# Gated delta-rule layer with an FP4 feed-forward part: k transposed once, smaller z and o, feed-forward by batch row

## The edit

The TensorE step `kt`, which transposed k for the state update, is gone. When `sumsq` has transposed k of the next tile into PSUM, ScalarE first copies it into kT, a ring of six slots of four heads, and then squares it in place. A new GpSimd step `kt` scales the slot by the last column of E; `ds` reads the slot. z (zs) and o (oo) keep one batch row in place of two, so `z` and `qs` of a row wait until the row before has been read. The layer norms, the quantisation of x, and the store work one batch row at a time. All five lists of ORDER are new, with other banks; of them only those of GpSimd and of the DMA queue are shown here.

```diff
+KT_RING = 6
...
-        unit.0.1 unit.1.0 unit.1.1 quant_x.4-1 quant_h.0.4-1 ff.0 sel.0+1 quant_h.1.4-1 ff.1 ecc.0+1 sel.1+1 sel.2+1
-        rstd.1-1 ecc.1+1 unit.0.0+1 nk+1 rstd.0 sel.3+1 ecc.2+1 ecc.3+1""",
+        rstd.0.1-1 quant_x.0.4-1 quant_h.0.4-1 quant_x.1.4-1 ff.0 kt.1.0 sel.0+1 kt.1.1 quant_h.1.4-1 rstd.1.0-1 sel.1+1
+        sel.2+1 ecc.0+1 ecc.1+1 ecc.2+1 sel.3+1 ff.1 nk+1 unit.0.0+1 rstd.0.0 ecc.3+1 rstd.1.1-1 kt.0.0+1 unit.0.1+1
+        kt.0.1+1 unit.1.0+1 unit.1.1+1""",
...
-        wl.0+1 wl.1+1 wl.2 wl.3 wl.4 wl.5 wl.6 wl.7 wl.8 wl.9 gout+1 gin.0+1 gin.1+1 gin.2+1 gin.3+1 store-1 load+2""",
+        wl.0+1 wl.1+1 wl.2 wl.3 wl.4 wl.5 wl.6 wl.7 wl.8 wl.9 gout+1 gin.0+1 gin.1+1 gin.2+1 gin.3+1 store.0-1 store.1-1
+        load+2""",
...
-        zs = sb("zs", [P, NB, H, D])
+        zs = sb("zs", [P, H, D])
...
-        ks = sb("ks", [P, H, P])
+        kT = sb("kT", [P, KT_RING, G, P])
         vt = sb("vt", [P, H, P])
-        oo = sb("oo", [P, NB, H, P])
+        oo = sb("oo", [P, H, P])
...
-        ln_step = tally("ln_step", 2 * (2 * NB + 1))
-        rstd_ready = tally("rstd_ready", 2)
+        ln_step = [tally(f"ln_step{n}", 3 * NB) for n in range(2)]
+        rstd_ready = [tally(f"rstd_ready{n}", NB) for n in range(2)]
         x1_ready = tally("x1_ready", NB)
-        quant = tally("quant", 10 * (1 + NB))
+        quant = tally("quant", 20 * NB)
         out_ready = tally("out_ready", NB)
-        stored = tally("stored", 16)
+        stored = [tally(f"stored{b}", 16) for b in range(NB)]
...
+        def kt_slot(t, g):
+
+            return kT[:, (NB * NG * t + g) % KT_RING]
+
+        def kt_before(t, g):
+
+            n = NB * NG * t + g - KT_RING
+            return n // (NB * NG), n % (NB * NG) // NG, n % NG
...
-            part = at[-1]
-            n, src, cols = ((0, x1[:, :, :].rearrange("p b c -> p (b c)"), NB * C) if kind == "quant_x" else
-                            (at[0] + 1, hh[:, 0:I], I))
+            half, part = at
+            n, src, cols = (2 * half, x1[:, half, :], C) if kind == "quant_x" else (2 * half + 1, hh[:, 0:I], I)
             step, behind = chain(eng, hold, *quant.at(t, 10 * n + min(2 * part, 7)))
-            quantise(behind, step, src, qy[:, 0:cols], qm[:, 0:cols], amax, cols, src if n else qy[:, 0:cols], part)
+            quantise(behind, step, src, qy[:, 0:cols], qm[:, 0:cols], amax, cols, qy[:, 0:cols] if kind == "quant_x" else src, part)
...
                 elif kind == "store":
-                    hold.wait_ge(*out_ready.at(t, NB))
-                    sp.dma_start(outr[t], x1[:, :, :]).then_inc(stored.sem, 16)
+                    b, = at
+                    hold.wait_ge(*out_ready.at(t, b + 1))
+                    sp.dma_start(outr[t, :, b, :], x1[:, b, :]).then_inc(stored[b].sem, 16)
...
-                    for x in ("kk", "kq", "kt"):
+                    for x in ("kk", "kq"):
                         hold.wait_ge(*empty(t - 1, x, g // NG, g % NG))
+                    hold.wait_ge(*kt_scaled.at(t - 1, g + 1))
...
-                elif kind == "kt":
-                    hold.wait_ge(*silu_done.at(t, H))
-                    for h in heads:
-                        last = pe.transpose(ps[:, col(h)], qk[:, par, H + h, b, :], ident)
...
-                    hold.wait_ge(*empty(t, "kt", b, rest[0]))
+                    hold.wait_ge(*kt_scaled.at(t, b * NG + rest[0] + 1))
                     for h in heads:
-                        last = pe.matmul(ps[:, col(h)], ks[:, h, :], yy[:, h, :], start=True, stop=True)
+                        last = pe.matmul(ps[:, col(h)], kt_slot(t, b * NG + rest[0])[:, h - heads[0], :], yy[:, h, :], start=True, stop=True)
...
-                    hold.wait_ge(*quant.at(t, 10))
+                    hold.wait_ge(*quant.at(t, 20 * b + 10))
                     for k in range(CB):
-                        c = b * C + k * P
+                        c = k * P
...
+                    if s >= 2:
+                        g = b * NG + s - 2
+                        hold.wait_ge(*full(kt_before(t, g)[0], "ds", *kt_before(t, g)[1:]))
+                        copy(kt_slot(t, g), ps[:, :].rearrange("p (h c) -> p h c", h=G)).then_inc(kt_copied.sem, 1)
+                        hold.wait_ge(*kt_copied.at(t, (s - 2) * NB + b + 1))
...
-                    hold.wait_ge(*gated.at(t - 1, H * b + G * (n + 1)))
+                    t0, b0 = half_before(t, b)
+                    hold.wait_ge(*gated.at(t0, H * b0 + G * (n + 1)))
                     hold.wait_ge(*full(t, kind, b, n))
-                    ins = act.activation(zs[:, b, n * G:(n + 1) * G, :], ps[:, :].rearrange("p (h d) -> p h d", h=G), ACT.Silu)
+                    ins = act.activation(zs[:, n * G:(n + 1) * G, :], ps[:, :].rearrange("p (h d) -> p h d", h=G), ACT.Silu)
...
-                    hold.wait_ge(*full(t - 1, "hT", b, rest[0]))
+                    hold.wait_ge(*full(t0, "hT", b0, rest[0]))
...
+                elif kind == "kt":
+
+                    b, n = at
+                    g = b * NG + n
+                    k = kt_slot(t, g)
+                    hold.wait_ge(*empty(t, "sumsq", n + 2, b))
+                    hold.wait_ge(*Ec_ready.at(t, g + 1))
+                    pool.tensor_tensor(k, k, E[:, g * G:(g + 1) * G, P - 1:P].broadcast_to([P, G, P]), ALU.mult).then_inc(kt_scaled.sem, 1)
...
-                if kind == "kt":
-
-                    hold.wait_ge(*Ec_ready.at(t, b * NG + rest[0] + 1))
-                    hold.wait_ge(*full(t0, "ds", b0, rest[0]))
-                    ins = dve.tensor_tensor(ks[:, hs, :], four, E[:, u0:u0 + G, P - 1:P].broadcast_to([P, G, P]), ALU.mult)
-                elif kind == "kk":
...
-            def layer_norm(t, src, n):
-                first = n * (2 * NB + 1)
-                for b in range(NB):
-                    dve.bn_stats(stats[:, b, :], src[:, b, :]).then_inc(ln_step.sem, 1)
-                hold.wait_ge(*ln_step.at(t, first + NB))
-                for b in range(NB):
-                    dve.bn_aggr(mv[:, b, :], stats[:, b, :]).then_inc(ln_step.sem, 1)
-                hold.wait_ge(*ln_step.at(t, first + 2 * NB))
-                dve.tensor_scalar(var[:, :], mv[:, :, 1], LN_EPS, None, ALU.add).then_inc(ln_step.sem, 1)
+            def layer_norm(t, src, n, b):
+                dve.bn_stats(stats[:, b, :], src[:, b, :]).then_inc(ln_step[n].sem, 1)
+                hold.wait_ge(*ln_step[n].at(t, 3 * b + 1))
+                dve.bn_aggr(mv[:, b, :], stats[:, b, :]).then_inc(ln_step[n].sem, 1)
+                hold.wait_ge(*ln_step[n].at(t, 3 * b + 2))
+                dve.tensor_scalar(var[:, b:b + 1], mv[:, b, 1:2], LN_EPS, None, ALU.add).then_inc(ln_step[n].sem, 1)
 
             def stage_c(t, kind, at):
+                b = at[0]
                 if kind == "ln":
-                    hold.wait_ge(*empty(t, "proj", NB - 1))
-                    layer_norm(t, x1pre, 0)
+                    hold.wait_ge(*empty(t, "proj", b))
+                    layer_norm(t, x1pre, 0, b)
```

More of the change, by code:

```diff
@@ L91 @@
-        conv.17+1@7 wt.4+1@5 qs.1.1@1 ks.1.1@4 ds.0.1@6 X64.1@2 hT.0.0@0 kt.1.1@3 conv.18+1@4 kq.1.0@7 hT.0.1@1
-        sumsq.2.0+1@0 conv.19+1@2 y.1.0@5 kq.1.1@7 proj.0@6 conv.20+1@3 wt.5+1@1 y.1.1@1 wt.6+1@1 conv.21+1@0 o.1.0@4
-        sumsq.2.1+1@5 o.1.1@7""",
-    "ACT": """
[L95 to L102, removed]
@@ L103 @@
-    "DVE": """
[L104 to L115, removed]
@@ new lines @@
+        ds.1.0-1@1 conv.20@7 conv.21@3 hq.1.1-2@6 kk.0.0@5 wt.4@2 z.1.1-1@0 kk.0.1@1 down.1-2@4 conv.22@3 wt.5@7
+        hT.1.0-1@1 ds.1.1-1@2 hT.1.1-1@0 kk.1.0@1 proj.1-1@4 kk.1.1@0 z.0.0@6 wt.6@4 conv.23@2 qs.0.0@6 xT+1@1 ks.0.0@7
+        conv.0+1@0 ba+1@4 P.2@5 conv.1+1@1 z.0.1@4 XX.2@3 conv.2+1@2 wt.7@6 kq.0.0@1 conv.3+1@4 vt.0.0@5 P.4@0
+        conv.4+1@1 conv.5+1@5 conv.6+1@6 XX.4@3 conv.7+1@4 xq.0-1@2 conv.8+1@7 P.8@0 gate.0.0-1@2 conv.9+1@5 vt.0.1@3
+        XX.8@0 qs.0.1@6 conv.10+1@4 conv.11+1@2 P.16@1 gate.0.1-1@6 wt.8@6 up.0.0-1@3 XX.16@5 up.0.1-1@0 wt.9@1 P32@7
@@ new lines @@
+        ks.0.1@1 conv.12+1@6 gsum+1@5 X32.0@2 X32.1@4 wt.10@0 kq.0.1@1 sumsq.0.0+1@7 P64.0@0 conv.13+1@1 wt.11@2 P64.1@3
+        X64.0@0 conv.14+1@5 X64.1@4 conv.15+1@3 y.0.0@0 y.0.1@2 ks.1.0@6 vt.1.0@1 conv.16+1@7 o.0.0@0 vt.1.1@5 o.0.1@3
+        wt.0+1@0 sumsq.0.1+1@1 xq.1-1@4 kq.1.0@2 hq.0.0-1@3 z.1.0@5 conv.17+1@6 gate.1.0-1@0 sumsq.1.0+1@2 up.1.0-1@4
+        wt.1+1@4 hq.0.1-1@3 wt.2+1@3 up.1.1-1@6 sumsq.1.1+1@2 kq.1.1@3 gate.1.1-1@0 sumsq.2.0+1@2 ds.0.0@4 hT.0.0@1
+        conv.18+1@0 wt.3+1@4 ds.0.1@5 down.0-1@6 sumsq.2.1+1@7 conv.19+1@1 hT.0.1@4 ks.1.1@2 sumsq.3.0+1@6 qs.1.0@3
@@ new lines @@
+        qs.1.1@7 y.1.0@5 proj.0@2 y.1.1@6 sumsq.3.1+1@2 o.1.0@5 o.1.1@7 hq.1.0-1@3""",
+    "ACT": """
+        z.1.1-1 conv.22 silu.9 hT.1.0-1 hT.1.1-1 silu.10 z.0.0 conv.23 xT+1 conv.0+1 gexp+1 conv.1+1 silu.11 z.0.1 XX.2
+        silu.0+1 qs.0.0 conv.2+1 conv.3+1 vt.0.0 conv.4+1 conv.5+1 conv.6+1 silu.1+1 XX.4 conv.7+1 conv.8+1 xq.0-1
```

(95 more changed lines are left out.)

## The computation

```python
qkvz = x @ W_qkvz; b_, a_ = x @ W_ba                 # q, k, v, z of 8 heads x 128
q, k, v = silu(causal_conv4([q, k, v]))
beta = sigmoid(b_); g = -exp(A_log) * softplus(a_ + dt_bias)
q, k = l2norm(q) * 128 ** -0.5, l2norm(k)
# for each chunk of tokens, one head; g is a running sum inside the chunk
tri  = tril((k * beta) @ k.T * decay, -1);  Tm = inverse(I + tri)
v_n  = Tm @ (v * beta) - Tm @ (k * beta * exp(g)) @ S
out  = (q * exp(g)) @ S + tril(q @ k.T * decay) @ v_n
S    = S * exp(g_last) + (k * exp(g_last - g)).T @ v_n
h = norm_weight * rmsnorm(out) * silu(z)
x = layernorm(x + h @ W_out)
ffn = fp4(silu(fp4(x) @ fp4(w_gate).T) * (fp4(x) @ fp4(w_up).T)) @ fp4(w_down).T
x = layernorm(x + ffn)
```

## The kernel as it stood

| | before |
|---|---|
| time, median of 3 (lowest to highest) | 3876.94 us (3875.76 to 3878.03) |
| time of the profiled execution | 3862.39 us |
| span of the profiled execution | 3860.7 us |
| granted clock of TensorE, mean, as a share of full speed | 0.974 |
| span by 32 tiles | 120.6 us |
| chain of work that ended last: TensorE | 86% |
| chain of work that ended last: issue | 7% |

### One profiled run, no edit

One profiled execution on the slowest core, in us unless ns is written; L12 is line 12 of the kernel. 1 busy time (PEld: TensorE's weight loads), 2 busy tenths in 40 slices (PEclk: granted clock), 3 DMA queues, 4 the chain that ended last, 5 costly groups with the idle time before them and its releaser, 6 DMA issues.

```text
span 3860.7 us, 133056 instructions
## 1 busy us (share of the span) xinstructions
PE 3530.8 (91%) x57164; PEld 2957.7 (77%) x57164; DVE 2846.8 (74%) x7252; ACT 2428.7 (63%) x7233; POOL 1012.8 (26%) x845
## 2 busy tenths in 40 slices
PE   4899999999999999999999998999999999999986
PEld 3677887777887777887777877778877778887775
DVE  7777777777877777877777766777777778777764
ACT  3566666666676665666656666666666666666652
POOL 0123231232322222331223222222312232322322
PEclk7899999999999999999999999999999999999998
DMA  3000000000000000000000000000000000000000
GB/s 95 12 11 19 18 18 14 13 19 13 18 18 13 19 13 13 18 18 14 13 13 18 18 13 15 13 17 18 18 14 13 13 19 18 18 14 18 14 11 6
DMA packets 52534, 67.08 MB, mean 17 GB/s; under 512 B 7656, under 2 KB 35176, under 8 KB 51944
## 3 DMA queue, kind: packets, MB, share of 16 engines
q1 hardware_dynamic: 51944, 58.56, 5.0%
HBM read 49.90 MB, written 8.65 MB: 15 GB/s over the span
## 4 chain that ended last, share of the span: by engine, by line
PE 86%; issue 7%; DVE 4%; POOL 1%; ACT 0%; DMA 0%; SPq 0%; POOLq 0%; DVEq 0%; ACTq 0%
PE bank L495 18%; PE bank L641 8%; PE bank L598 6%; PE bank L626 5%; PE bank L539 5%; PE bank L520 5%; PE bank L564 5%; PE bank L556 5%; PE bank L651 4%; PE bank L604 3%; PE bank L616 3%; PE bank L610 3%; PE bank L502 3%; PE bank L591 2%; PE bank L585 2%
## 5 line engine op out<-in xcount | busy, mean ns | idle before, releaser
L495 PE MATMUL bank<-xT,wq 128*128 128x262 f32 x3072 | 852.6, 403 | 11.5 <-issue 5.5
L907 DVE SCALAR_TENSOR_TENSOR qk<-bank,cw,qk 128x256 f32<-128x256 f32 x1536 | 639.1, 474 | 71.4 <-ACT qk L689 71.4
L495 PEld LDWEIGHTS bank<-xT,wq 128*128 128x128 f32 x3072 | 548.3, 195 | 102.3 <-issue 25.5
L345 POOL TENSOR_TENSOR qy<-qy,qm 128x704 f32<-128x704 f32 (+1 forms) x96 | 148.0, 1542 | 1675.4 <-DVE qm L343 1675.4
L907 DVE SCALAR_TENSOR_TENSOR vv<-bank,cw,vv 128x256 f32<-128x256 f32 x768 | 328.1, 476 | 52.6 <-ACT vv L689 49.0
L641 PE MATMUL bank<-wgu,xqT 128*128 128x352 f32 x1024 | 357.5, 472 | 4.0 <-DVE qk L907 1.3
L689 ACT ACTIVATE qk<-bank,cw 128x256 f32<-128x256 f32 x512 | 233.9, 469 | 200.6 <-PE bank L495 198.1
L736 ACT ACTIVATE bank<-bank 128x128 f32<-128x128 f32 x1024 | 273.9, 270 | 136.8 <-PE bank L502 136.8
L556 PE MATMUL bank<-XX,MK 32*32 32x32 f32 x16384 | 189.0, 196 | 129.5 <-issue 126.4
L556 PEld LDWEIGHTS bank<-XX,MK 32*32 32x32 f32 x16384 | 164.2, 106 | 177.0 <-issue 169.6
L598 PE MATMUL bank<-S,qk 128*128 128x128 f32 x2048 | 283.3, 285 | 9.1 <-issue 6.6
(11 more groups left out here) (165 smaller groups left out, 7890.3 us busy)
## 6 DMA issues: line engine op xcount, KB each, us to landing
E<-gate_rows SPq DMA_DIRECT2D x128, 256.0 KB, 3.3
xin<-in_L_attn_x_dram SPq DMA_DIRECT2D x32, 256.0 KB, 2.7
out_dram<-x SPq DMA_DIRECT2D x32, 256.0 KB, 2.1
wq<-in_L_attn_W_qkvz_dram SPq DMA_DIRECT2D x8, 512.0 KB, 7.1
wo<-in_L_attn_W_out_dram SPq DMA_DIRECT2D x1, 1024.0 KB, 8.0
gate_rows<-gT SPq DMA_DIRECT2D x32, 8.0 KB, 1.3
cst<-in_constants_dram SPq DMA_DIRECT2D x1, 464.0 KB, 3.3
hh<-in_L_ffn_w_gate_dram SPq DMA_DIRECT2D x2, 176.0 KB
```

The costliest lines, as they stand in the source:

```text
L495: last = pe.matmul(ps[:, 0:NB * (HALO + P)], wq[:, k, col:col + D], xT[:, par, k, :, :], start=(k == 0), stop=(k == CB - 1))
L907: dve.scalar_tensor_tensor(out=a, in0=src[:, :, k:k + P], scalar=cw[:, j, k:k + 1], in1=a, op0=ALU.mult, op1=ALU.add).then_inc(conv_tapped ...
```

## On the chip

The kernel now needs 6.2% less time.

The kernel after takes 3637.68 us (median of 4 runs, 3636.48 to 3640.9), the kernel before 3877.49 us in the runs beside it: a ratio of 0.9381, 95% interval 0.9365 to 0.9397. That is 240 us less, about three times the 80 to 84 us that were forecast, and outside the range. The profiled execution of the kernel after took 3637.63 us with a span of 3635.9 us and a mean granted clock of 0.982.

The account below looks back on a forecast made before the run. The prediction took TensorE's list, busy 91% of the span, to bound the kernel: 3877 us less 80 to 84 us gives 3793 to 3797 us. It forecast 3796 us, range 3768 to 3850 us.

Parts of the forecast that it names:

- TensorE is the bound: Whole kernel: TensorE, busy 91% of the span, sets tile time; work leaving its list saves nearly one for one.
- That the issue time of the 32x32 groups stays because their matmul count stays: Ahead of the 32x32 matmul groups on TensorE: 129.5 and 86.0 us idle, nearly all issue, should stay.
- 80 to 84 us for the k transposes: State update: removing 512 k transposes saves TensorE 80.9 us, with 3.2 us of idle time before them.
- The path through ScalarE and GpSimd (copy, scaling, one row of o and z) that might make TensorE wait: Ahead of state updates: waits of 3.5 us a tile would cost 112 us, giving about 3908 us; slower 0.09.

## Afterwards

### Why the prediction was wrong

The main cause: in the kernel before TensorE ran out of instructions in one stretch of every tile, and the new order puts enough long matmuls into that stretch to cover the time in which its instructions arrive. The eight groups of 32x32 matmuls of the inversion took 18.04 us a tile before and 11.64 us after, which is 6.40 of the 7.40 us won a tile, with the same matmuls. Idle time put down to issue (TensorE waits for nothing that the profile shows) fell from 211 to 43 us ahead of them. With the groups moved together again in the changed kernel (the lists of three engines and one bank number edited, the rest of the change kept), the time went from 3638 to 3953 us and the issue time to 241 us. With half of those matmuls left out of the kernel before, in its own order, 368 us went where the work itself was an estimated 186 us, and the issue time fell to 13 us.

- **TensorE is the bound: right, but too coarse.** 91% busy over the span is an average of two stages: over 24 middle tiles TensorE was busy 22.3 of 29.5 us in the inversion's stretch and 86.8 of 87.0 us in the rest of the tile. What bounded the first was the arrival of its instructions, 256 in about 3.7 us, while a group uses 256 in about 1.3 us. The change left that stretch about as long (31.9 us) and brought TensorE's work in it to 30.1 us; the rest of the tile fell to 77.2 us.
- **That the issue time of the 32x32 groups stays because their matmul count stays: the step that failed.** It took the idle time for a property of the group. It depends on what stands around the groups: with 1.6 us of other work between two of them on average it was 211 us, with 2.9 us it was 43 us. The prediction had that idle time in its rows, nearly as much as the whole gain, and asked neither why it was there nor what the new list of TensorE puts between the groups.
- **80 to 84 us for the k transposes: mis-sized.** From start to start they took 1.87 us a tile, 60 us in all; the busy column (80.9 us) counts the tail of each group, which the next group overlaps. Taking them off TensorE alone, in the old order, won 13 us, as the gaps and other waits took the rest back; transposing k twice in the new order cost 28 us, as a wait on VectorE had hidden part. So what the forecast called the whole gain is a small part of it, between 13 and 60 of the 240 us.
- **The path through ScalarE and GpSimd (copy, scaling, one row of o and z) that might make TensorE wait: rightly held unlikely.** The copy took 601 ns and the scaling 1048 ns against 595 and 1058 forecast; the state update's words took 3.57 us a tile after, 3.66 before. ScalarE ended at 2390 us and not at 2505 us, mostly because 64 table loads of 1283 ns fell away (82 us). What was given back is elsewhere: 1.02 us a tile ahead of the output projection, where TensorE now waits for VectorE (24.5 us over the span), and 0.57 us in the gate and up matmuls.
- **Granted clock: not in the forecast.** Away from start and end, 79 us before and 24 us after were spent at the lower level. Of the 23 spells in the two kernels, 21 began in the inversion's stretch, where TensorE sits idle in the gaps, and the other two right behind it. What 55 us at half clock cost is estimated at no more than 28 us, which is within the numbers above and not beside them.

What stays open: the ring, the smaller z and o, and the feed-forward part by batch row were not undone one at a time. They may be what let the new order and its banks exist: spreading the groups in the old kernel without them and without new banks brought the issue time to 77 us but the total to 4042 us, with 212 us of new waits for ScalarE, mostly conv words that waited until it had read their bank. Whether the old buffers with a well-chosen set of banks would reach 3640 us wasn't tried.

### What to carry to other kernels

Idle time put down to "issue" in the middle of a group of tiny matmuls deserves the question of whether instructions arrive in time: count them (matmuls and weight loads) over a stretch, divide by the packets of the engine's instruction queue, and compare with the spacing of those packets. If the stretch is short of instructions, move long matmuls between the short ones, and give each word a bank that has been read long before. And price a matmul group from its start to the start of the next, not by its busy time.

### What the runs showed of the hardware

TensorE's instructions came in packets of 16 KB, 256 instructions each, 3.72 us apart (median) in the starved stretch of the kernel before, at about 1.1 us a packet in flight and with the DMA engines at 2% there. A gap ended about 1.4 us after a landing, and the first gap of a stretch came 249 to 496 instructions after the start of its first group. The starvation reached the 128x128 matmuls between the groups as well, which were cut after six of eight. In this kernel every spell at the lower clock level away from start and end began within 32 us of the start of that stretch.
